# LoRA product of a post-LN attention block: three float32r terms instead of one plain float32 product

**Profiler page.** The page is one execution under the profiler, slowest core; times in us unless marked ns, Lnnn a source line. Parts: engine busy times, 40 slices in busy tenths (PEclk is TensorE's granted clock), DMA queues, the critical chain, the costliest instruction groups (busy, mean ns, idle before and its releaser), DMA issues.

```text
span 337.2 us, 7240 instructions
## 1 busy us (share of the span) xinstructions
PE 322.3 (96%) x2487; PEld 169.7 (50%) x2487; DVE 256.6 (76%) x787; ACT 216.5 (64%) x418; POOL 135.3 (40%) x268
## 2 busy tenths in 40 slices
PE   8999989999999999999999999999999999999992
PEld 3676445455353344454444544544544434558882
DVE  3557968978888899888889889888886961047664
ACT  4754737645657796848757668478585786952431
POOL 8845325433547585347222123212141122331553
PEclk9999999999999999999999999999999999999998
DMA  6886494874244120020010100000000000000002
GB/s 202 289 163 170 132 183 120 225 230 118 53 148 155 36 63 5 3 47 3 3 48 33 48 4 3 0 31 3 3 0 3 32 2 1 2 33 1 0 33 93
DMA packets 16643, 22.96 MB, mean 68 GB/s; under 512 B 3232, under 2 KB 10560, under 8 KB 16608
## 3 DMA queue, kind: packets, MB, share of 16 engines
q1 hardware_dynamic: 16608, 22.51, 24.4%
HBM read 16.29 MB, written 6.03 MB: 66 GB/s over the span
## 4 chain that ended last, share of the span: by engine, by line
PE 71%; DMA 7%; DVE 7%; ACT 4%; issue 4%; SPq 3%; POOL 2%; POOLq 0%; DVEq 0%; ACTq 0%
PE PS L1337 18%; PE PS L1195 16%; PE PS L1135 15%; PE PS L1359 15%; DMA QS<-NMR 3%; ACT PB L856 2%; PE PS L1263 2%; PE PS L1255 2%; DVE scrap L917 2%; DVE MX L910 2%; DMA scr_q<-parts 2%; DMA X<-in_L_attn_x_turned_dram 1%; SPq L490 1%; PE PS L1149 1%; SPq L502 1%
## 5 line engine op out<-in xcount | busy, mean ns | idle before, releaser
L856 ACT ACTIVATE PB<-PS 128x512 f32<-128x512 f32 x288 | 155.6, 604 | 59.1 <-PE PS L1359 57.9
L917 DVE CUSTOM_DVE_ANT_0 scrap<-PS,mask 128x128 bf16<-128x128 f32 (+3 forms) x256 | 111.5, 487 | 17.6 <-PE PS L1135 17.1
L1135 PE MATMUL PS<-KS,QS 96*128 96x512 bf16 (+3 forms) x384 | 107.9, 329 | 2.1 <-DVE MX L910 1.0
L1359 PE MATMUL PS<-QS,KS 99*128 99x512 bf16 x288 | 106.2, 381 | 1.8 <-DMA QS<-NMR 1.4
L910 DVE TENSOR_REDUCE MX<-PS 128x1 f32<-128x512 f32 x128 | 81.9, 684 | 12.4 <-PE PS L1135 11.7
L696 POOL TENSOR_SCALAR_AFFINE_SELECT PB<-PB 128x256 f32<-128x256 f32 (+1 forms) x96 | 46.4, 485 | 104.3 <-ACT PB L856 101.2
L1337 PE MATMUL PS<-PB,VX 128*32 128x256 f32 (+1 forms) x1280 | 78.8, 364 | 0.6 <-ACT PB L856 0.3
L1135 PEld LDWEIGHTS PS<-KS,QS 96*128 96x128 bf16 x384 | 32.9, 98 | 49.4 <-issue 13.6
L1337 PEld LDWEIGHTS PS<-PB,VX 128*32 128x32 f32 x1280 | 33.5, 109 | 41.9 <-issue 19.0
L1195 PE MATMUL PS<-XT,WQ 128*128 128x512 f32 x144 | 45.4, 439 | 0.5 <-ACT NMR L744 0.4
L1359 PEld LDWEIGHTS PS<-QS,KS 99*128 99x128 bf16 x288 | 27.5, 98 | 31.4 <-ACT PB L856 7.9
(11 more groups left out here) (93 smaller groups left out, 263.6 us busy)
## 6 DMA issues: line engine op xcount, KB each, us to landing
scr_q<-parts SPq DMA_DIRECT2D x8, 384.0 KB, 4.0
QS<-scr_q SPq DMA_DIRECT2D x15, 192.0 KB, 2.9
X<-in_L_attn_x_turned_dram SPq DMA_DIRECT2D x8, 256.0 KB, 6.3
X<-in_L_attn_x_dram SPq DMA_DIRECT2D x8, 256.0 KB, 3.1
out_dram<-TC SPq DMA_DIRECT2D x8, 256.0 KB, 2.0
QS<-scr_q SPq DMA_DIRECT2D x15, 128.0 KB, 3.0
RAW<-in_L_attn_Wo_dram SPq DMA_DIRECT2D x2, 512.0 KB, 5.9
RAW<-in_L_ffn_W_dram SPq DMA_DIRECT2D x2, 512.0 KB, 9.0
```

The costliest lines, as they stand in the source:

```text
L856: nc.scalar.activation(PB[:, cyc % NP_BUF, k, :], PS[:, score_bank(e), :], ACT.Exp, scale=SCALE)\
L917: last = nc.vector.tensor_tensor_reduce(out=scrap[:, n % 2, (j - j0) * width:(j - j0 + 1) * width], in0=bank[:, j - j0, :], in1=mask[:, HT ...
L1135: last = nc.tensor.matmul(PS[:, CHUNK_BANK[n], k * width:(k + 1) * width], QS[0:ROWS, u % SLOTS, j, qb * P:(qb + 1) * P], KS[0:ROWS, g, k0 ...
L1359: nc.tensor.matmul(PS[:, score_bank(e), :], KS[0:NROW, u % G, kb * P:(kb + 1) * P], QS[0:NROW, u % SLOTS, heads[0]:heads[-1] + 1, s * HQ + ...
```

**Old kernel.**

| | before |
|---|---|
| time, median of 3 runs | 339.38 us (339.26 to 340.31) |
| profiled execution | 339.0 us, span 337.2 us |
| granted TensorE clock, mean | 0.996 |
| TensorE matmul busy | 322.3 us (96%) |
| VectorE busy | 256.6 us (76%) |
| ScalarE busy | 216.5 us (64%) |
| GpSimd busy | 135.3 us (40%) |
| chain that ended last | TensorE 71%, DMA 7%, VectorE 7%, ScalarE 4%, issue 4% |

**Computes.**

```python
def attn(x, Wq, Wkv, Wo, bo):                      # x: (1, 1024, 512)
    q = jnp.dot(x, Wq) ...                         # 32 heads of 16
    kv = jnp.dot(x, Wkv) ...                       # 8 groups, each shared by 4 heads
    scores = where(causal, -inf, einsum('bhqd,bhkd->bhqk', q, k))
    ctx = einsum('bhqk,bhkd->bhqd', softmax(scores / 4), v)
    return jnp.dot(ctx, Wo) + bo

def ffn(x, lora_A, lora_B, W, bias, lora_weights): # lora_A (8, 16, 512), lora_B (8, 512, 16)
    h = jnp.einsum('bsd,nrd->nbsr', x, lora_A)
    coef = (2 * lora_weights)[:, None, None]
    lora_out = jnp.einsum('nbsr,nor->bso', h, lora_B * coef)
    return jnp.einsum('bsd,od->bso', x, W) + bias + lora_out

x = layernorm(x + attn(x, ...))
x = layernorm(x + ffn(x, ...))
```

**Modification.** Each of the four LoRA products becomes three float32r matmuls. ScalarE writes the high parts of A and of the scaled B in cycle 7, GpSimd the low parts in cycle 8. They lie in the memory that later holds W's low parts, so GpSimd makes those only after the last LoRA product, in cycles 20 to 23 instead of 13, 16, 19 and 22. The LoRA matrices and the two bias vectors are loaded at cycle 4 of SyncE's program instead of 5, and B is scaled in cycle 7 instead of 8.

```diff
--- before.py
+++ after.py
@@ -164,10 +164,11 @@
         POOL_AT.setdefault(c, []).append(("bias", b))
 
 
-    WO_AT, LORA_AT, W_AT, SCALE_AT, X_AT = (2, 3), 5, (5, 6), 8, (8, 10, 13, 16)
+    WO_AT, LORA_AT, W_AT, SCALE_AT, X_AT = (2, 3), 4, (5, 6), 7, (8, 10, 13, 16)
     for c, job in FILL.items():
         if job[0] == "WE":
-            POOL_AT.setdefault(c + 3, []).append(("we", job[2]))
+            POOL_AT.setdefault(20 + job[2], []).append(("we", job[2]))
+    POOL_AT.setdefault(SCALE_AT + 1, []).extend([("lora", 0), ("lora", 1)])
     WO_HIGH_AT = [15, 18, 21, 23]
 
 
@@ -298,6 +299,8 @@
         XT = sb("XT", [P, 2, NC, T], F32R)
         WE = XT[:, 0, :, 0:D]
         WEL = XT[:, 1, :, 0:D]
+
+        LORA_HIGH, LORA_LOW = [WEL[:, 0, :], WEL[:, 2, :]], [WEL[:, 1, :], WEL[:, 3, :]]
         CT = XT[:, :, :, D:D + 2 * P].rearrange("p a c (b t) -> p b a c t", b=2)
         X1T = XT[:, :, :, D + 2 * P:D + 4 * P].rearrange("p a c (b t) -> p b a c t", b=2)
         WQ = sb("WQ", [P, 2, NC, D + 2 * KD], F32R)
@@ -375,6 +378,7 @@
         wv_high, wv_split = sem("wv_high"), sem("wv_split")
         wq_high, wq_split = sem("wq_high"), sem("wq_split")
         b_scaled = sem("b_scaled")
+        lora_high, lora_split = sem("lora_high"), sem("lora_split")
         wo_high, wo_split = sem("wo_high"), sem("wo_split")
         rest_split = sem("rest_split")
         parts_ready = sem("parts_ready")
@@ -630,9 +634,16 @@
             pool.wait_ge(nm_parts, 1)
             low_part(4)
 
+            def split_lora(k):
+
+                pool.wait_ge(lora_high, k + 1)
+                nc.gpsimd.tensor_tensor(LORA_LOW[k], (a_raw, bT)[k], LORA_HIGH[k].bitcast(F32), ALU.subtract)\
+                    .then_inc(lora_split, 1)
+
             def split_w(c):
 
                 pool.wait_ge(we_high, c + 1)
+                pool.wait_ge(job_done, JOB[("WE", 0, NC - 1)] + 1)
                 nc.gpsimd.tensor_tensor(WEL[:, c, :], w_raw[:, c, :], WE[:, c, :].bitcast(F32), ALU.subtract)\
                     .then_inc(we_split, 1)
 
@@ -699,7 +710,7 @@
                 if cyc - 1 in FILL and FILL[cyc - 1][0] in ("WO", "FF"):
                     root()
                 for job in POOL_AT.get(cyc, []):
-                    {"low": low_part, "we": split_w, "x": residual_input, "wo": split_wo, "bias": add_bias}[job[0]](job[1])
+                    {"low": low_part, "we": split_w, "lora": split_lora, "x": residual_input, "wo": split_wo, "bias": add_bias}[job[0]](job[1])
             for kind, i in TAIL_POOL:
                 if kind == "root":
                     root()
@@ -801,6 +812,14 @@
             def wq_high_half(k):
                 act.wait_ge(wq_rest_in if k else wq_in, 16)
                 nc.scalar.activation(wq_part(0, k), wq_part_raw(k), ACT.Copy).then_inc(wq_high, 1)
+
+            def lora_high_halves():
+
+                act.wait_ge(ab_in, 48)
+                act.wait_ge(job_done, JOB[("Q", 0, NC - 1)] + 1)
+                nc.scalar.activation(LORA_HIGH[0], a_raw, ACT.Copy).then_inc(lora_high, 1)
+                act.wait_ge(b_scaled, 1)
+                nc.scalar.activation(LORA_HIGH[1], bT, ACT.Copy).then_inc(lora_high, 1)
 
             def wo_high_half(c):
 
@@ -875,6 +894,8 @@
                     x1_high(b, MISC_BANK[job])
                 if cyc in ROWS_AT and ROWS_AT[cyc] > 1:
                     turn_rows(ROWS_AT[cyc])
+                if cyc == SCALE_AT:
+                    lora_high_halves()
                 if cyc in WO_HIGH_AT:
                     wo_high_half(WO_HIGH_AT.index(cyc))
             evacuate(NU - 1, 1)
@@ -1238,8 +1259,11 @@
                 elif kind == "WE":
 
                     if part == parts - 1:
-                        pe.wait_ge(b_scaled, 1)
-                        last = nc.tensor.matmul(bank, a_raw[:, c * P:(c + 1) * P], bT, start=True, stop=True)
+                        pe.wait_ge(lora_split, 2)
+                        rows = slice(c * P, (c + 1) * P)
+                        nc.tensor.matmul(bank, LORA_HIGH[0][:, rows], LORA_HIGH[1], start=True, stop=False)
+                        nc.tensor.matmul(bank, LORA_HIGH[0][:, rows], LORA_LOW[1], start=False, stop=False)
+                        last = nc.tensor.matmul(bank, LORA_LOW[0][:, rows], LORA_HIGH[1], start=False, stop=True)
                 if part == parts - 1:
                     last.then_inc(job_done, 1)
 
```

**After the run.** The edit hardly moved the run time (-0.32%).

| | before | after |
|---|---|---|
| time, median of 22 runs each | 339.83 us (338.34 to 340.43) | 338.53 us (337.72 to 340.49) |
| after / before | | 0.9968, 95% interval 0.9953 to 0.9982 |
| profiled execution, span | 339.0 us, 337.2 us | 338.45 us, 336.7 us |

A forecast was written before the change was run, and what follows sets the result against it. The prediction took TensorE to set the pace where the change acts, busy 96% of the span, with VectorE close behind. Its terms, -0.64 - 0.4 + 0.1 = -0.94 us, gave 338.5 us, range 337.7 to 339.6 us.

The forecast's parts named there:

- the two outcomes that were given the most chance: Whole kernel: within 0.3% of before, chance 0.48, and faster by over 0.3%, chance 0.42.
- The term for the loads: SyncE's five loads a cycle sooner: W starts about 2.5 us sooner, regaining 0.4 of TensorE's 0.62 us idle for maxima.
- The term for the products: TensorE's chain: three float32r matmuls take 0.70 us against 0.86 us for one float32 product, saving 0.64 us over four.
- room for VectorE: VectorE, nearly as full as TensorE, may keep a little of the summed gain; no size given.
- The step that failed: Cycles 7 and 8: ScalarE's copies and GpSimd's subtractions add nothing; cycles 20 to 23: W's low parts may cost 0.1 us.
- The other way that the prediction named: Crowded GpSimd delays masks and maxima twice by 1.16 us, leaving about 340.8 us; slower by over 0.3% had chance 0.10.

**Why the prediction was right, and which of its terms were mis-sized.**

The forecast was 338.5 us, from three terms: -0.64 us for the four products, -0.4 us for the loads, +0.1 us for work moved to GpSimd. The measured time was 338.53 us, against 339.83 us. The direction held, and the gain of 0.32% (0.18% to 0.47%) lies at the border between the two outcomes that were given the most chance. That the time was met to 0.03 us is luck, as the sum below shows. The order of the causes did not hold: the products were forecast as the larger term, and the loads were; two of the three terms were several times larger than forecast, with opposite signs.

**The main cause: loads out of the way of the rows of maxima.** Moving the five loads alone took the kernel from 339.83 to 338.31 us (ratio 0.9954, interval 0.9928 to 0.9979), as much as the whole change. SyncE, which issues the DMA transfers, had issued nothing from 49.4 to 53.9 us, and then the LoRA matrices, the biases and W (2 MB) and more queries together from 57.5 us. At 67 us, when the small rows of maxima of the fourth unit were issued, that backlog was still in transit: the slowest row took 5.2 us to land, against 1.8 us after the change, and in the profiled execution TensorE stood idle for it for 0.62 us. With the loads at 50 us that idle time is nil. Three other ways to thin the backlog also took it away: W sooner instead (338.43 us, ratio to before 0.9950), only the biases sooner (338.55 us, 0.9968), only the LoRA matrices sooner (338.19 us, 0.9961). The DMA page of the Trainium skill ("DMA: Bandwidth & Descriptors", section "Queues, rings and completion order") says that all of SyncE's transfers share one row of rings, consumed in ring order on each DMA engine. The traces agree in that the slowest transfer of 4 KB took 5.2 us behind the backlog, and 7.6 us in another execution, against 1.8 us in the kernel after and 2.6 to 3.5 us in the other kernels with loads moved.

**The term for the loads was mis-sized: 0.4 us forecast, 1.2 to 1.6 us measured.** The forecast priced it by the idle time of 0.62 us in one execution, which at 339.0 us was faster than the median of 339.83. In three traces of kernels with the late loads the same instruction waited 0.19, 0.62 and 2.97 us. The longest wait was in a kernel with only W's low parts moved, and it cost more than itself: TensorE, having stood idle for 2.97 us, then ran at a granted clock of 0.50 (1.2 GHz), and took 3.71 us for work that took 2.10 us in the trace of before. On one chip the times of before ranged from 338.11 to 343.81 us where the kernel with the loads sooner stayed within 337.31 to 339.23 us; before's 22 runs beside the kernel after stayed below 340.5 us. A wait that hangs on a transfer behind a backlog has a distribution, and one trace gives one draw of it. By the stretches of the two traces the loads were worth 0.68 us; the medians show 1.52 us, or 1.20 us without before's two longest runs, and the ratio 1.56 us.

**The term for the products held: 0.64 us forecast, 0.62 us in the traces.** In the chain of waits a plain float32 product of 128 x 128 by 128 x 512 took 0.86 us and three float32r matmuls 0.70 us. With the plain product put back into the kernel after, a stretch of the trace with three of the four products took 34.50 us instead of 34.02, and all four together 0.62 us more. The forecast left room for VectorE, busy 76% of the span, to keep a little of it; it kept next to none. The page "FP8 and Floating Point Precision" of the Trainium skill (section "TensorE Precision Notes") says that full float32 makes four passes through the array; the trace comes near it, with 0.86 us against 0.23 to 0.24 us for one float32r matmul, 3.7 times.

**The step that failed: GpSimd and ScalarE were said to take the new work in their idle time, at no cost in cycles 7 and 8 and at 0.1 us in cycles 20 to 23.** The kernel after with the plain product put back, which still makes the parts of A and B without using them and W's low parts late, took 339.04 us, against 338.31 us for the kernel before with the loads alone moved: 0.73 us. The traces place 0.55 us of it, in three parts, read between the instants at which TensorE turns the row maxima of one unit and those of a later one. First, 0.17 us: the two low parts, 2.51 us of GpSimd in one piece, stand ahead of the split of the next unit's maxima, which in the kernel after ended at 75.51 us instead of 72.57 us, 0.15 us before TensorE turned them; that is about the 0.14 us which the chain of before shows between the end of a split and the turn that waits for it. Second, 0.14 us: B is now scaled in cycle 7, and VectorE's scaling overlaps a GpSimd subtraction on the chain, which takes 1.32 us instead of 1.16; it does so in all three kernels with the scaling there and in none of the seven others, though no run moved the scaling alone. Third, 0.24 us from W's low parts, which alone, in the kernel before, made the stretch from unit 7's turn to unit 8's take 9.90 us instead of 9.66. ScalarE's copies show no cost: from the turn ahead of them to the fourth unit's first score matmul it is 6.32 us with them and without. GpSimd is busy 40% of the span, but it works in program order, and its short link in the chain of the maxima can't pass a long subtraction. The other way that the prediction named, that a crowded GpSimd delays masks and maxima at two places by a whole subtraction of 1.16 us each and leaves 340.8 us, had the mechanism for the maxima; the delays were 0.17 and 0.24 us.

**The sum.** Loads -1.52, products -0.62, parts and low parts +0.73 make -1.41 us; measured were -1.30 us by the medians and -0.6 to -1.6 us by the interval of the ratio. (By the medians the products are -0.51 us, from 339.04 to 338.53, and the sum is then -1.30 us.) Against the forecast the loads gave 1.1 us more and the parts cost 0.6 us more, which leaves a gain 0.4 to 0.5 us larger than forecast; and the forecast counted from 339.38 us, the median of three runs, where 22 gave 339.83 us. The two differences cancel in the predicted time, which is luck.

**What stays open.** The backlog is not bytes alone. With the loads sooner and a second copy of W in their place, as many bytes (2 MB) were issued in the same stretch, but they moved at 366 GB/s from 60 to 66 us where before moved 202 GB/s, and no wait returned. The two bias loads, which read one row of 2 KB for all 128 partitions, landed 5.4 and 7.4 us after their issue, A and B after 2.9 and 3.0 us; that they are slow to move is likely, but moving them alone was no better than moving the LoRA matrices alone, so they are not the only cause. Also open is 0.18 us of the 0.73, which no stretch shows, and which 12 runs of each kernel hardly resolve.

**What to carry to other kernels.**

A small transfer on the critical path is priced by what was issued in the ten microseconds before it: look for idle time of the issuing engine earlier and move large loads there, any of them, until the backlog is gone, or nearly so, when the small one is issued. Don't size such a wait from one trace; compare the spread of the times. And an engine busy 40% still delays the chain when a long piece of new work is put directly ahead of its short link, so put it behind that link or cut it up.

**What the runs showed of the hardware that was not expected.**

- The wait for the same 4 KB transfers, behind the same issues, was 0.62 us in one execution and 2.97 us in another; the slowest landed after 5.2 and 7.6 us.
- After the wait of 2.97 us TensorE's granted clock was 0.50 from 77 to 79 us (the level of 1.2 GHz); after the wait of 0.62 us it was 1.00. The stretch around the longer wait grew by 3.92 us, 1.6 us of it from the clock.
- A GpSimd subtraction of 128 x 512 took 1.32 to 1.33 us in the three traces in which VectorE's scaling of a 128 x 512 matrix overlapped its start, and 1.16 us in the seven in which it didn't.
- Loads of 256 KB that read one row for all partitions landed after 5.4 and 7.4 us, those of the same size that read 128 rows after 2.9 and 3.0 us, just ahead of them in the same queue. The order makes a part of that difference, and how large a part was not measured.
- Outside the stretches that an edit touched, the traces repeat closely: the time from unit 8's turn to unit 15's is 157.14 to 157.20 us in all ten kernels. The beginning does not repeat so closely: unit 2's turn comes at 54.85 to 55.59 us. Costs of 0.1 to 0.3 us, which 12 runs don't resolve, can be read from such stretches.
